# Masking the low-rank rows of a two-layer transformer choice by choice, and adding the last low-rank product in token layout

## The chip, the cores and the metric

The kernel runs on one core of a Trainium2 chip. The metric is the time of one execution on the device in microseconds (us), the median of several runs. Everything is written out by hand: five engines each have a program of their own, they wait for one another on semaphores, and nothing reorders what stands in a program.

## The reference

Two pre-norm transformer layers over 1024 tokens (4 sequences of 256) of width 256. The first layer's end and its mixture of experts play no part here. The second layer's feed-forward block is a gated unit with a low-rank correction of each matrix, chosen per token by a router with two choices `k`. Cut to what matters:

```python
rw, sel = top_k(softmax(x @ Wg.T), 2)            # two choices per token, weights rw
for k in range(2):
    e = sel[:, k]
    x1 = x @ W1.T + (A1[e] @ x) @ B1[e].T        # F = 896, rank 32, 8 experts
    x3 = x @ W3.T + (A3[e] @ x) @ B3[e].T
    x2 = silu(x1) * x3
    down = x2 @ W2.T                             # 256 wide
    a2 = (A2 @ x2)[e]                            # all 8*32 rows are computed, those of e kept
    out = out + (down + a2 @ B2[e].T) * rw[:, k]
x = x + out
```

## The kernel before

**Layout.** In the second layer's feed-forward block (`ffn1` on TensorE, and loops of the same shape on ScalarE and VectorE) tokens lie along the free dimension: a half `c` of the 1024 tokens is `C` = 512 columns. `F` is cut into `FT1` = 7 slices `f`; `it = 7*c + f` counts 14 steps. The 256 low-rank rows are `ET` = 2 tiles `et` of 128 partitions, the 256 output features `KT` = 2 tiles `ht`. Every product is made of three float32r matmuls (`three`: high times high, low times high, high times low), with a value split into a high part (ScalarE, `high`, a cast) and a low part (VectorE, `low`, a subtraction). The routing weight is multiplied in before the down products, so both choices add into one sum.

**Banks.** Over the 7 steps of a half PSUM banks 2 and 3 gather the low-rank rows of choice 0, banks 4 and 5 those of choice 1, banks 6 and 7 the down product, features by tokens. Banks 0 and 1 hold the gate and up products.

**End of a half.** TensorE makes the last step's `a2(it, 0)` (signals `ad0_mm`), then in `a2_second_and_down` `a2(it, 1)` and the down product (signals `ad1_mm`). VectorE then multiplies banks 2 to 5 with the mask of the expert chosen (`A2m<-PB,MSK`, four instructions), adds the two choices (`A2m<-A2m`), and with ScalarE splits the sum into `A2h` and `A2l`, one tile `et` after the other. `lora_up2` multiplies these with `B2` (in `ABh`, `ABl`) onto banks 6 and 7: 12 matmuls of 512 columns. ScalarE and VectorE copy one bank each to `DT1`, `to_tokens` transposes that in 8 pieces of 128x128 back to tokens by features, and `transposed_add` adds it to the residual `X`, which SP's queue sends out. This happens twice. After half 0 TensorE has other work between: `lora_down(1, ...)` ahead of and behind the down product, and the next half's first products behind `lora_up2(0)`; VectorE goes on to the masks of half 1 (`lora_masked(1, ...)`, L1233). After half 1 nothing else is left.

What sets the order are the programs as written and the semaphores; there is no planner.

Of the kernel before, what the change touches and what calls it, by code (L numbers as in the profile page):

```python
# [27 lines left out]
ALU = mybir.AluOpType  # L28
ACT = mybir.ActivationFunctionType
AX = mybir.AxisListType  # L30

B, S, H = 4, 256, 256
T = B * S
NT = T // 128
KT = H // 128
C = 512
# [42 lines left out]
def two_layers(nc, x, wqkv0, bqkv0, wqkv1, bqkv1, wo, bo, wr, w0, we, a13, w1, out):  # L79
# [5 lines left out]
    def sem(name):  # L85
        if name not in sems:
            sems[name] = ctx.enter_context(nc.semaphore(name))
        return sems[name]
# [4 lines left out]
    with ctx:  # L93
# [134 lines left out]
        def cols(c):  # L228
            return slice(c * C, (c + 1) * C)
# [25 lines left out]
        def tsl(t):  # L255
            return slice(t * 128, (t + 1) * 128)
# [261 lines left out]
        def _(act):  # L518
# [257 lines left out]
            for c in range(NC):  # L776
                for f in range(FT1):
                    it = c * FT1 + f
                    for k in range(2):
                        if k and 2 <= it + 1 < NIT1:  # L780
                            w1_high(it + 1, 0)
                        act.wait_ge(sem("x1_mm"), 2 * it + k + 1)
                        if it:
                            act.wait_ge(sem("x2m"), 2 * it + k - 1)
                        a.activation(SK[:, k, :], PB[0][:], ACT.Silu).then_inc(sem("silu1"), 1)
                        if it == 0 and k == 0:
                            router_logits(1, 1)
                            take_spread(range(6, 8))
                        if it == 0 and k == 1:

                            act.wait_ge(sem("pick"), 4)
                            act.wait_ge(sem("spread_mm"), 8)
                            widen(0, 1)
                        if it == 1 and k == 0:
                            take_spread(range(8, 16))
                        act.wait_ge(sem("x2w"), 2 * it + k + 1)
                        if it:

                            act.wait_ge(sem("ad0_mm" if k == 0 else "ad1_mm"), it)
                        high(XKh[:, k, :], XK[:, k, :], "x2_hi")  # L800
                        if it == 0 and k == 0:
                            router_exp(1)
                    act.wait_ge(sem("x2s"), it + 1)
                    high(XKh[:, 2, :], XK[:, 2, :], "x2s_hi")
                    if 2 <= it + 1 < NIT1:
                        w1_high(it + 1, 1)
                if c == 0:
                    lora_high(1, (0,))
                for et in range(ET):
                    act.wait_ge(sem("a2_sum"), ET * c + et + 1)  # L810
                    high(A2h[:, et, :], A2m[:, 0, et, :], "a2_hi")
                if c == 0:
                    lora_high(1, (1,))
                act.wait_ge(sem("d1_mm"), c + 1)
                a.activation(DT1[:, 0, cols(c)], PB[6][:], ACT.Copy).then_inc(sem("dt_act1"), 1)


        @block.vector
        def _(dve):
# [399 lines left out]
            def down_output(c):  # L1219
                dve.wait_ge(sem("d1_mm"), c + 1)  # L1220
                v.tensor_copy(DT1[:, 1, cols(c)], PB[7][:]).then_inc(sem("dt_dve1"), 1)  # L1221
# [28 lines left out]
            for c in range(NC):  # L1250
# [35 lines left out]

                    lora_low(1, (0,))

                dve.wait_ge(sem("ad1_mm"), FT1 * (c + 1))
                dve.wait_ge(sem("spread_in"), 8 * c + MASK_1)  # L1290
                def a2_low(et):
                    dve.wait_ge(sem("a2_hi"), ET * c + et + 1)
                    low(A2l[:, et, :], A2m[:, 0, et, :], A2h[:, et, :], "a2_lo")

                for et in range(ET):
                    for k in range(2):
                        v.tensor_tensor(A2m[:, k, et, :], PB[2 + 2 * k + et][:], MSK[:, et, k, 4 * c:4 * c + 4, :], ALU.mult)\  # L1297
                         .then_inc(sem("a2_masked"), 1)
                    if et:
                        a2_low(et - 1)  # L1300
                    dve.wait_ge(sem("a2_masked"), 4 * c + 2 * et + 2)
                    v.tensor_tensor(A2m[:, 0, et, :], A2m[:, 0, et, :], A2m[:, 1, et, :], ALU.add).then_inc(sem("a2_sum"), 1)  # L1302
                a2_low(ET - 1)
                if c == 0:
                    lora_low(1, (1,))
                    lora_masked(1, 0, 0)
                    lora_masked(1, 0, 1)
                    down_output(0)
                    lora_masked(1, 1, 0)
                    lora_masked(1, 1, 1)  # L1310
                else:
                    down_output(1)
            transposed_add("dt_T1", 2, 4, 4, (0, 1), "x_final")


# [1 line left out]
        def _(pe):  # L1317
# [456 lines left out]
            def ffn1():  # L1774
# [60 lines left out]
                def a2_second_and_down(it):  # L1835
                    pe.wait_ge(sem("x2_hi"), 2 * it + 2)
                    pe.wait_ge(sem("x2_lo"), 2 * it + 2)
                    a2(it, 1)
                    pe.wait_ge(sem("x2s_hi"), it + 1)
                    pe.wait_ge(sem("x2s_lo"), it + 1)  # L1840
                    for ht in range(KT):
                        wh, wl = part(it, 8 + ht)
                        last = three(PB[6 + ht][:], wh, wl, XKh[:, 2, :], XKl[:, 2, :], it % FT1 == 0, False)
                    last.then_inc(sem("ad1_mm"), 1)

                def lora_down(c, w):
# [48 lines left out]
                def dt_ready(c_):  # L1895
                    pe.wait_ge(sem("dt_act1"), c_ + 1)
                    pe.wait_ge(sem("dt_dve1"), c_ + 1)

                pe.wait_ge(sem("x_att1"), 4)
                attended(1)  # L1900
                router(1, 0)
# [21 lines left out]
                for c in range(NC):  # L1923
                    if c:
                        pe.wait_ge(sem("a_lo"), 4 * (c + 1))
                    for f in range(FT1):
                        it = c * FT1 + f
                        if it:
                            first_slot(it, c)
                        if it == FT1:  # L1930
                            to_tokens(DT1, (0,), lambda c_: 6, dt_ready, "dt_T1")
                        if it == 1:

                            pe.wait_ge(sem("centred"), 2)
                            spread(range(8, 16))
                            pe.wait_ge(sem("spread_in"), len(SPREAD))
                        if f:
                            if it == FT1 + 1:

                                pe.wait_ge(sem("x_final"), 4)  # L1940
                            a2_second_and_down(it - 1)
                        second_slot(it, c)
                        a2_first(it)
                    if c == 0:
                        lora_down(1, 0)
                    a2_second_and_down(c * FT1 + FT1 - 1)
                    if c == 0:
                        lora_down(1, 1)
                    lora_up2(c)
                to_tokens(DT1, (1,), lambda c_: 0, dt_ready, "dt_T1")  # L1950

            pe.wait_ge(sem("ident"), 1)
            attention(0)
# [80 lines left out]
```

## Time and profile before

| | us |
|---|---|
| median of 3 runs (lowest, highest) | 726.02 (725.31, 729.67) |
| profiled execution, its own time | 723.57 |
| its span in the profile | 720.2 |
| mean granted TensorE clock, share of full | 0.987 |
| PE busy | 663.8 (92%) |
| DVE busy | 372.6 (52%) |
| ACT busy | 275.8 (38%) |

The span runs from the first recorded instruction to the last; the 3.4 us around it belong to the execution but not to any engine's work. PE is TensorE, DVE VectorE, ACT ScalarE, POOL GpSimd, PEld TensorE's weight loads. TensorE's two clocks are 1.2 and 2.4 GHz; 1.00 in the column PEclk is 2.4 GHz. The engine is busy nearly throughout, so the profile is read for the places where it is not, or where it runs slowly.

### The profile page before, as it was taken

Reading aid. Unit: us, or ns where it says so; the run is one execution under the profiler, and the core shown is the slowest. Engines: PE = TensorE matmul, PEld = TensorE weight load, DVE = VectorE, ACT = ScalarE, POOL = GpSimd, SP = SyncE. Lnnn points to the kernel's source line nnn. Section 1 sums busy time; section 2 is a strip of 40 time slices with the busy share of each in tenths; the row PEclk is TensorE's granted clock in tenths of the full one; section 3 lists DMA queues with packets and bytes.
Section 4 is the critical chain, followed back from the end, with each engine's and each line's share of the span. In section 5 each row is a group of like instructions: output and inputs, shape, how many; then the busy total and the mean of one; then the engine's idle time right before and its main releaser. Section 6 shows DMA issues by size and latency. Waiting matters only on the chain. (4 is left out here: it accounts for less than half of the span.)

```text
span 720.2 us, 10964 instructions
## 1 busy us (share of the span) xinstructions
PE 663.8 (92%) x3985; PEld 484.9 (67%) x3985; DVE 372.6 (52%) x860; ACT 275.8 (38%) x489; POOL 199.8 (28%) x236
## 2 busy tenths in 40 slices
PE   7999978999989999999997999989899998899995
PEld 6656645778756666666676656667578886688873
DVE  7656654743343333333335656858934447844444
ACT  4466645333311112121213476745543333233331
POOL 6223540276102121212123023640223321223210
PEclk9999999999999999999998999999999999999997
DMA  2700047664222121221225000010102121021200
GB/s 81 223 2 2 1 186 297 262 213 143 86 81 45 29 45 31 38 38 31 30 45 189 1 2 3 23 45 0 45 5 84 44 88 44 1 88 44 74 0 29
DMA packets 20594, 48.94 MB, mean 68 GB/s; under 512 B 2368, under 2 KB 13504, under 8 KB 20544
## 3 DMA queue, kind: packets, MB, share of 16 engines
q1 hardware_dynamic: 16464, 43.11, 17.6%
q0 software_dynamic: 4080, 5.15, 4.2%
q8 instruction: 33, 0.54, 0.3%
q14 instruction: 17, 0.14, 0.1%
HBM read 37.82 MB, written 10.43 MB: 67 GB/s over the span
## 5 line engine op out<-in xcount | busy, mean ns | idle before, releaser
L385 POOL TENSOR_TENSOR W1L<-W1R,W1H 128x1024 fp32r<-128x1024 f32 (+1 forms) x28 | 52.2, 1865 | 145.1 <-ACT W1H L523 145.1
L1720 PE MATMUL PB<-WE,XGT 128*128 x184 | 82.9, 593 | 0.4 <-issue 0.4
L892 DVE TENSOR_REDUCE MX<-PB 128x2 f32<-128x512 f32 (+1 forms) x96 | 60.6, 684 | 37.2 <-PE PB L1418 37.1
L498 POOL DMA_INDIRECT total<-RY,out_row x23 | 36.0, 1564 | 154.1 <-DVE RY L1176 154.1
L723 ACT ACTIVATE RHT<-PB 128x512 f32<-128x512 f32 x23 | 13.7, 597 | 140.3 <-PE PB L1763 140.3
L620 ACT ACTIVATE P<-PB 128x512 f32<-128x512 f32 x96 | 52.1, 595 | 23.7 <-PE PB L1495 19.7
L523 ACT ACTIVATE XKh<-XK 128x512 fp32r<-128x512 f32 x42 | 26.6, 633 | 82.8 <-DVE XK L1268 81.5
L1770 PE MATMUL PB<-WE,RHT 128*128 x230 | 55.7, 389 | 0.8 <-ACT RHT L723 0.8
L1260 DVE TENSOR_TENSOR XM<-SK,PB 128x512 f32<-128x512 f32 x28 | 19.2, 686 | 71.8 <-PE PB L1324 38.0
L1720 PEld LDWEIGHTS PB<-WE,XGT 128*128 128x128 f32 x184 | 33.3, 190 | 33.8 <-issue 33.7
L1770 PEld LDWEIGHTS PB<-WE,RHT 128*128 128x128 f32 x230 | 41.8, 190 | 12.5 <-issue 7.7
L432 POOL TENSOR_SCALAR_AFFINE_SELECT P<-P 128x256 f32<-128x256 f32 x64 | 26.8, 422 | 69.1 <-ACT P L620 67.1
L1168 DVE COPY RHT<-PB 128x128 f32<-128x128 f32 x23 | 6.7, 292 | 63.4 <-PE PB L1763 63.4
L1322 PE MATMUL PB<-XKh,W1H 128*128 128x512 f32 x84 | 33.2, 396 | 3.8 <-DVE XKl L833 1.8
L833 DVE TENSOR_TENSOR XKl<-XK,XKh 128x512 fp32r<-128x512 f32 x42 | 29.1, 692 | 12.9 <-ACT XKh L523 12.4
L1324 PE MATMUL PB<-XKl,W1H 128*128 128x512 f32 x84 | 32.8, 390 | 0.0
L1323 PE MATMUL PB<-XKh,W1L 128*128 128x512 f32 x84 | 32.7, 390 | 0.0
L1322 PE MATMUL PB<-XTh,WH 128*128 128x512 f32 x80 | 31.7, 397 | 0.5 <-ACT counts L688 0.5
L385 POOL TENSOR_TENSOR WL<-WR,WH 128x768 fp32r<-128x768 f32 x10 | 18.7, 1872 | 46.2 <-ACT WH L523 46.2
L1324 PE MATMUL PB<-XTl,WH 128*128 128x512 f32 x80 | 31.4, 393 | 0.0
L1323 PE MATMUL PB<-XTh,WL 128*128 128x512 f32 x80 | 31.2, 391 | 0.0
L1103 DVE TENSOR_TENSOR HM<-SG,PB 128x512 f32<-128x512 f32 x20 | 13.7, 687 | 32.1 <-PE PB L1324 24.9
(271 smaller groups left out, 1574.7 us busy)
## 6 DMA issues: line engine op xcount, KB each, us to landing
WE<-in_we SPq DMA_DIRECT2D x16, 960.0 KB, 7.2
W1R<-in_w SPq DMA_DIRECT2D x14, 768.0 KB, 4.3
WR<-in_w SPq DMA_DIRECT2D x10, 384.0 KB, 3.9
slots<-empty SPq DMA_DIRECT2D x1, 2990.0 KB, 12.7
XG<-slots SPq DMA_DIRECT2D x23, 130.0 KB, 2.1
X<-in_x SPq DMA_DIRECT2D x4, 256.0 KB, 4.3
total<-X SPq DMA_DIRECT2D x1, 1024.0 KB, 4.7
X<-total SPq DMA_DIRECT2D x4, 256.0 KB, 3.8
```

The source lines that it names most:

```text
L385: g.tensor_tensor(dst, src, f32(hi), ALU.subtract).then_inc(sem(then), 1)
L432: g.affine_select(out=v, in_=v, compare_op=ALU.is_ge, fill=0.0, base=0, pattern=[[0, 2], [1, 128]], channel_multiplier=-1).then_inc(sem("z ...
L498: g.indirect_dma_start(out=total0, out_offset=bass.IndirectOffsetOnAxis(ap=out_row[:, i % 4:i % 4 + 1], axis=0), in_=RY[:, i % 2, :], in_o ...
L523: a.activation(dst, src, ACT.Copy).then_inc(sem(then), 1)
L620: a.activation(dst(slot), src, ACT.Exp, scale=D ** -0.5).then_inc(sem("exp"), 1)
L833: v.tensor_tensor(dst, src, f32(hi), ALU.subtract).then_inc(sem(then), 1)
L892: v.tensor_reduce(out_(slot), bank_view(PB[A_BANKS[(2 * unit + slot) % 4]][:]), axis=AX.X, op=ALU.max)\
L1322: mm(out_, wh, xh, start=start, stop=False)
L1323: mm(out_, wl, xh, start=False, stop=False)
L1324: return mm(out_, wh, xl, start=False, stop=stop)
L1720: last = mm(PB[3 * (j % 2) + n][:], XGT[:, j % 2, kt, :], cols_of(ev, kt * WGU + n * 512, 512), start=kt == 0, stop=kt == KT - 1)
L1770: last = mm(PB[7][:, 128:128 + H], RHT[:, i % 2, k, :], cols_of(before, KT * WGU + k * H, H), start=k == 0, stop=k == IT0 - 1)
```

## The change

Three things, all around the end of a half:

1. VectorE masks choice 0 (banks 2 and 3) when `ad0_mm` says that choice is complete, and choice 1 (banks 4 and 5) on a new semaphore `a2_mm`, given by the last matmul of `a2(it, 1)`. Before, all four waited for `ad1_mm`, the end of the down product. This holds for both halves.
2. In half 1 the down product ends its sum itself. ScalarE copies both of its banks to `DT1` as soon as it is complete, ahead of the high parts of the low-rank rows.
3. In half 1 `lora_up2` and `to_tokens` are replaced by `last_tokens`: 8 matmuls of `DT1` with the identity put the down product into banks 0 and 1 as tokens by features, and the low-rank product is added there in the same layout, with the low-rank rows of 128 tokens as the stationary operand and 256 columns of `B2` as the moving one: 24 matmuls of 256 columns in place of 12 of 512. Then come the same four additions to `X`.

```diff
--- before.py
+++ after.py
@@ -807,12 +807,17 @@
                 if c == 0:
                     lora_high(1, (0,))
                 for et in range(ET):
+                    if c and et == 0:
+
+                        act.wait_ge(sem("ad1_mm"), NIT1)
+                        for ht in range(KT):
+                            a.activation(DT1[:, ht, cols(1)], PB[6 + ht][:], ACT.Copy).then_inc(sem("dt_act1"), 1)
                     act.wait_ge(sem("a2_sum"), ET * c + et + 1)
                     high(A2h[:, et, :], A2m[:, 0, et, :], "a2_hi")
                 if c == 0:
                     lora_high(1, (1,))
-                act.wait_ge(sem("d1_mm"), c + 1)
-                a.activation(DT1[:, 0, cols(c)], PB[6][:], ACT.Copy).then_inc(sem("dt_act1"), 1)
+                    act.wait_ge(sem("d1_mm"), 1)
+                    a.activation(DT1[:, 0, cols(0)], PB[6][:], ACT.Copy).then_inc(sem("dt_act1"), 1)
 
 
         @block.vector
@@ -1286,19 +1291,24 @@
 
                     lora_low(1, (0,))
 
-                dve.wait_ge(sem("ad1_mm"), FT1 * (c + 1))
-                dve.wait_ge(sem("spread_in"), 8 * c + MASK_1)
                 def a2_low(et):
                     dve.wait_ge(sem("a2_hi"), ET * c + et + 1)
                     low(A2l[:, et, :], A2m[:, 0, et, :], A2h[:, et, :], "a2_lo")
 
+                def a2_masked(k, et):
+                    v.tensor_tensor(A2m[:, k, et, :], PB[2 + 2 * k + et][:], MSK[:, et, k, 4 * c:4 * c + 4, :], ALU.mult)\
+                     .then_inc(sem("a2_masked"), 1)
+
+                dve.wait_ge(sem("spread_in"), 8 * c + MASK_1)
+                dve.wait_ge(sem("ad0_mm"), FT1 * (c + 1))
                 for et in range(ET):
-                    for k in range(2):
-                        v.tensor_tensor(A2m[:, k, et, :], PB[2 + 2 * k + et][:], MSK[:, et, k, 4 * c:4 * c + 4, :], ALU.mult)\
-                         .then_inc(sem("a2_masked"), 1)
+                    a2_masked(0, et)
+                dve.wait_ge(sem("a2_mm"), FT1 * (c + 1))
+                for et in range(ET):
+                    a2_masked(1, et)
                     if et:
                         a2_low(et - 1)
-                    dve.wait_ge(sem("a2_masked"), 4 * c + 2 * et + 2)
+                    dve.wait_ge(sem("a2_masked"), 4 * c + 3 + et)
                     v.tensor_tensor(A2m[:, 0, et, :], A2m[:, 0, et, :], A2m[:, 1, et, :], ALU.add).then_inc(sem("a2_sum"), 1)
                 a2_low(ET - 1)
                 if c == 0:
@@ -1308,8 +1318,6 @@
                     down_output(0)
                     lora_masked(1, 1, 0)
                     lora_masked(1, 1, 1)
-                else:
-                    down_output(1)
             transposed_add("dt_T1", 2, 4, 4, (0, 1), "x_final")
 
 
@@ -1835,12 +1843,12 @@
                 def a2_second_and_down(it):
                     pe.wait_ge(sem("x2_hi"), 2 * it + 2)
                     pe.wait_ge(sem("x2_lo"), 2 * it + 2)
-                    a2(it, 1)
+                    a2(it, 1).then_inc(sem("a2_mm"), 1)
                     pe.wait_ge(sem("x2s_hi"), it + 1)
                     pe.wait_ge(sem("x2s_lo"), it + 1)
                     for ht in range(KT):
                         wh, wl = part(it, 8 + ht)
-                        last = three(PB[6 + ht][:], wh, wl, XKh[:, 2, :], XKl[:, 2, :], it % FT1 == 0, False)
+                        last = three(PB[6 + ht][:], wh, wl, XKh[:, 2, :], XKl[:, 2, :], it % FT1 == 0, it == NIT1 - 1)
                     last.then_inc(sem("ad1_mm"), 1)
 
                 def lora_down(c, w):
@@ -1895,6 +1903,28 @@
                 def dt_ready(c_):
                     pe.wait_ge(sem("dt_act1"), c_ + 1)
                     pe.wait_ge(sem("dt_dve1"), c_ + 1)
+
+                def last_tokens():
+                    def place(t):
+                        return PB[t // 2], (t % 2) * H
+
+                    pe.wait_ge(sem("dt_act1"), 3)
+                    for t in range(4):
+                        bank, at0 = place(t)
+                        for ht in range(KT):
+                            mm(bank[:, at0 + ht * 128:at0 + ht * 128 + 128], DT1[:, ht, C + t * 128:C + t * 128 + 128], ident[:],
+                               start=t % 2 == 0 and ht == 0, stop=False, skip_group_check=True)
+                    for et in range(ET):
+                        pe.wait_ge(sem("a2_hi"), ET + et + 1)
+                        pe.wait_ge(sem("a2_lo"), ET + et + 1)
+                        for t in range(4):
+                            bank, at0 = place(t)
+                            o = slice(1024 + et * 256, 1024 + et * 256 + H)
+                            for xa, wb in ((A2h, ABh), (A2h, ABl), (A2l, ABh)):
+                                last = mm(bank[:, at0:at0 + H], xa[:, et, tsl(t)], wb[:, o], start=False,
+                                          stop=et == ET - 1 and xa is A2l, skip_group_check=True)
+                            if et == ET - 1 and t % 2:
+                                last.then_inc(sem("dt_T1"), 1)
 
                 pe.wait_ge(sem("x_att1"), 4)
                 attended(1)
@@ -1946,8 +1976,9 @@
                     a2_second_and_down(c * FT1 + FT1 - 1)
                     if c == 0:
                         lora_down(1, 1)
-                    lora_up2(c)
-                to_tokens(DT1, (1,), lambda c_: 0, dt_ready, "dt_T1")
+                    if c == 0:
+                        lora_up2(0)
+                last_tokens()
 
             pe.wait_ge(sem("ident"), 1)
             attention(0)
```

TensorE at the very end of its program, before. The first row is the down product's last matmul, `A2h`/`A2l` are the low-rank rows, `DT_113` is `DT1`.

```order
L1324 MATMUL PB<-XKl,W1H 128x512
L1322 MATMUL PB<-A2h,ABh 128x512 [waits a2_lo,a2_hi]
L1323 MATMUL PB<-A2h,ABl 128x512
L1324 MATMUL PB<-A2l,ABh 128x512
L1322 MATMUL PB<-A2h,ABh 128x512
...
L1322 MATMUL PB<-A2h,ABh 128x512 [waits a2_lo,a2_hi]
L1323 MATMUL PB<-A2h,ABl 128x512
...
L1324 MATMUL PB<-A2l,ABh 128x512
L1351 MATMUL PB<-ident,DT_113 128x128 [waits dt_dve1,dt_act1]
L1351 MATMUL PB<-ident,DT_113 128x128 x7
```

TensorE at the same place, after.

```order
L1332 MATMUL PB<-XKl,W1H 128x512
L1915 MATMUL PB<-ident,DT_113 128x128 [waits dt_act1]
L1915 MATMUL PB<-ident,DT_113 128x128 x7
L1924 MATMUL PB<-ABh,A2h 128x256 [waits a2_lo,a2_hi]
L1924 MATMUL PB<-ABl,A2h 128x256
L1924 MATMUL PB<-ABh,A2l 128x256
L1924 MATMUL PB<-ABh,A2h 128x256
...
L1924 MATMUL PB<-ABh,A2h 128x256 [waits a2_lo,a2_hi]
L1924 MATMUL PB<-ABl,A2h 128x256
L1924 MATMUL PB<-ABh,A2l 128x256
```

The 8 products with the identity now stand ahead of the wait for the low-rank rows, which are now the stationary operand (named second).

VectorE from the last step's last low part to the first addition to `X`, before.

```order
L833 TENSOR_TENSOR XKl<-XK,XKh 128x512 [waits x2s_hi]
L1297 TENSOR_TENSOR A2m<-PB,MSK 128x512 [waits spread_in,ad1_mm]
L1297 TENSOR_TENSOR A2m<-PB,MSK 128x512
L1302 TENSOR_TENSOR A2m<-A2m 128x512 [waits a2_masked]
L1297 TENSOR_TENSOR A2m<-PB,MSK 128x512 x2
L833 TENSOR_TENSOR A2l<-A2m,A2h 128x512 [waits a2_hi]
L1302 TENSOR_TENSOR A2m<-A2m 128x512 [waits a2_masked]
L833 TENSOR_TENSOR A2l<-A2m,A2h 128x512 [waits a2_hi]
L1221 COPY DT_113<-PB 128x512 [waits d1_mm]
L1003 TENSOR_TENSOR X<-X,PB 128x256 [waits dt_T1]
L1003 TENSOR_TENSOR X<-X,PB 128x256
```

VectorE at the same place, after.

```order
L838 TENSOR_TENSOR XKl<-XK,XKh 128x512 [waits x2s_hi]
L1299 TENSOR_TENSOR A2m<-PB,MSK 128x512 [waits ad0_mm,spread_in]
L1299 TENSOR_TENSOR A2m<-PB,MSK 128x512
L1299 TENSOR_TENSOR A2m<-PB,MSK 128x512 [waits a2_mm]
L1312 TENSOR_TENSOR A2m<-A2m 128x512 [waits a2_masked]
L1299 TENSOR_TENSOR A2m<-PB,MSK 128x512
L838 TENSOR_TENSOR A2l<-A2m,A2h 128x512 [waits a2_hi]
L1312 TENSOR_TENSOR A2m<-A2m 128x512 [waits a2_masked]
L838 TENSOR_TENSOR A2l<-A2m,A2h 128x512 [waits a2_hi]
L1008 TENSOR_TENSOR X<-X,PB 128x256 [waits dt_T1]
L1008 TENSOR_TENSOR X<-X,PB 128x256
```

Three masks now stand ahead of the first sum with waits of their own, and the copy of a bank to `DT1` is gone.

ScalarE's last instructions, before.

```order
L523 ACTIVATE XKh<-XK 128x512 [waits ad1_mm,x2w]
L523 ACTIVATE XKh<-XK 128x512 [waits x2s]
L523 ACTIVATE A2h<-A2m 128x512 [waits a2_sum] x2
L815 ACTIVATE DT_113<-PB 128x512 [waits d1_mm]
```

ScalarE's last instructions, after.

```order
L523 ACTIVATE XKh<-XK 128x512 [waits ad1_mm,x2w]
L523 ACTIVATE XKh<-XK 128x512 [waits x2s]
L814 ACTIVATE DT_113<-PB 128x512 [waits ad1_mm]
L814 ACTIVATE DT_113<-PB 128x512
L523 ACTIVATE A2h<-A2m 128x512 [waits a2_sum] x2
```

Both copies to `DT1` now stand ahead of the two high parts, behind a wait for the down product.

## Rows read from the trace of the kernel before

**Rows 1.** Who waited for whom on TensorE, whole span: us, times, longest.

```profile
PE PB L1322 <- DVE A2l L833: 5.6, 3, 4.0
```

**Rows 2.** Busy time by stretch: us, PE, PEld, DVE, ACT, POOL, clock, DMA.

```profile
607.80:620.70 12.90, 10.51 (x47) 7.57 (x45) 12.79 (x21) 2.22 (x5) 0.00 (x0) 1.00 0.00 1
626.00:699.70 73.70, 73.70 (x323) 60.41 (x322) 32.58 (x49) 26.46 (x41) 19.74 (x11) 1.00 0.16 50
...
705.00:709.00 4.00, 0.22 (x1) 0.25 (x2) 3.96 (x7) 0.63 (x1) 0.00 (x0) 0.84 0.00 0
709.00:715.00 6.00, 5.24 (x12) 3.55 (x12) 1.62 (x3) 1.23 (x2) 0.00 (x0) 0.54 0.00 0
```

**Rows 3.** Timeline of TensorE, last stretch: start, us, instruction, idle before and releaser.

```profile
703.01 0.39 PE L1324 MATMUL PB<-XKl,W1H 128*128 128x512 f32 x1
...
704.40 0.39 PE L1324 MATMUL PB<-XKl,W1H 128*128 128x512 f32 x1
...
708.78 0.76 PE L1322 MATMUL PB<-A2h,ABh 128*128 128x512 f32 x1 [4.00 <-DVE A2l L833]
708.92 0.33 PEld L1323 LDWEIGHTS PB<-A2h,ABl 128*128 128x128 f32 x1
...
713.61 0.63 PE L1324 MATMUL PB<-A2l,ABh 128*128 128x512 f32 x1
...
715.12 1.06 PE L1351 MATMUL PB<-ident,DT 128*128 128x128 f32 x8 [0.88 <-DVE DT L1221]
```

**Rows 4.** Timeline of VectorE, last stretch.

```profile
700.94 1.42 DVE L833 TENSOR_TENSOR XKl<-XK,XKh 128x512 fp32r<-128x512 f32 x2
704.82 1.29 DVE L1297 TENSOR_TENSOR A2m<-PB,MSK 128x512 f32<-128x512 f32 x2 [2.47 <-PE PB L1324]
706.15 0.69 DVE L1302 TENSOR_TENSOR A2m<-A2m 128x512 f32<-128x512 f32 x1
...
707.95 0.68 DVE L833 TENSOR_TENSOR A2l<-A2m,A2h 128x512 fp32r<-128x512 f32 x1
708.55 0.69 DVE L1302 TENSOR_TENSOR A2m<-A2m 128x512 f32<-128x512 f32 x1
709.93 0.69 DVE L833 TENSOR_TENSOR A2l<-A2m,A2h 128x512 fp32r<-128x512 f32 x1 [0.70 <-ACT A2h L523]
...
715.78 1.42 DVE L1003 TENSOR_TENSOR X<-X,PB 128x256 f32<-128x256 f32 x4 [0.81 <-PE PB L1351]
```

**Rows 5.** Timeline of ScalarE: two copies out of PSUM, and the last stretch.

```profile
607.75 1.06 ACT L523 ACTIVATE AH<-PB 128x512 fp32r<-128x512 f32 x2
...
706.87 0.63 ACT L523 ACTIVATE A2h<-A2m 128x512 fp32r<-128x512 f32 x1 [5.24 <-DVE A2m L1302]
...
714.27 0.60 ACT L815 ACTIVATE DT<-PB 128x512 f32<-128x512 f32 x1 [4.37 <-PE PB L1324]
```

**Rows 6.** Timeline of TensorE: a run of 256-column matmuls, and one of float32 products.

```profile
468.94 0.39 PE L1322 MATMUL PB<-woh,XTh 128*128 128x256 f32 x1
469.16 0.28 PE L1323 MATMUL PB<-woh,XTl 128*128 128x256 f32 x1
...
471.66 0.28 PE L1324 MATMUL PB<-wol,XTh 128*128 128x256 f32 x1
...
500.21 1.95 PE L1875 MATMUL PB<-ident,wtop 128*128 128x128 f32 x16
```

**Rows 7.** Timeline around the end of half 0, TensorE and VectorE.

```profile
600.62 0.69 DVE L833 TENSOR_TENSOR AL<-PB,AH 128x512 fp32r<-128x512 f32 x1 [0.22 <-ACT AH L523]
...
602.76 1.29 DVE L1297 TENSOR_TENSOR A2m<-PB,MSK 128x512 f32<-128x512 f32 x2 [1.45 <-PE PB L1324]
...
605.90 0.68 DVE L833 TENSOR_TENSOR A2l<-A2m,A2h 128x512 fp32r<-128x512 f32 x1
...
606.73 0.47 PE L1322 MATMUL PB<-A2h,ABh 128*128 128x512 f32 x1 [1.23 <-DVE A2l L833]
...
608.72 0.47 PE L1322 MATMUL PB<-A2h,ABh 128*128 128x512 f32 x1 [0.37 <-DVE A2l L833]
```

## The prediction

> **What bounds the kernel now.** I began with who waits for whom on TensorE, since it is busy 92% of the span: its waits for the low part `A2l` come to 5.6 us in three places [rows 1], 4.0 of them at once. Then busy time by stretch: between 626.0 and 699.7 TensorE is busy for the whole 73.70 us [rows 2], so half 1 is bound by it, and anything that lets it enter half 1 earlier moves the whole of it. Behind 704.8 it is the other way round: TensorE does 0.22 us of work in the 4 us to 709.0, while VectorE is busy 3.96, and from 709 to 715 the granted clock is 0.54 of full, which is almost all at 1.2 GHz [rows 2]. The timelines name the steps. The down product's last matmul ends at 704.40 + 0.39 = 704.79 [rows 3]; the masks start 0.03 later, the low part of tile 0 is there at 707.95 + 0.68 = 708.63 and that of tile 1 at 709.93 + 0.69 = 710.62 [rows 4]. TensorE runs its 12 products from 708.78 to 713.61 + 0.63 = 714.24, first to last start in 4.83 us, so 0.44 each, where at full clock the same shape took 0.23 (704.40 less 703.01 is six of them). Then come the copies to `DT1` at 714.27 [rows 5], 8 transposes at 715.12 [rows 3], and four additions that end at 715.78 + 1.42 = 717.20 [rows 4]. Only the output transfer follows.
>
> **Half 0, masks earlier.** At the end of half 0 VectorE ends the preceding low part at 600.62 + 0.69 = 601.31 and waits 1.45 us for the down product, to 602.76 [rows 7]. Choice 0 has long been summed by then, and choice 1's last matmul stands six products ahead of the down product's end, so about 1.4 us before it: the masks need no wait. VectorE's pitch from one instruction to an independent next is 0.60 (708.55 less 707.95), from one to a dependent next 0.73 (0.69 and 0.04: 706.15 less 706.11) [rows 4]. Three masks start at 601.22, 601.82 and 602.42, the first sum at 603.15, its high part at 603.87 (0.63, [rows 5]), its low part at 604.53, the second sum at 605.13, its high part at 605.85, its low part at 606.51. Before, the two low parts started at 605.90 [rows 7] and 607.88 (0.84 ahead of the product at 608.72, as 605.90 is 0.83 ahead of 606.73). So both come 1.37 us earlier. TensorE waited 1.23 and 0.37 us for them [rows 7]; it now has no wait for the first, since its work ahead of it ends at 605.50 (606.73 less 1.23), and the second starts at 607.35 in place of 608.72. What is late next is VectorE: from 607.8 to 620.7 it is busy 12.79 of 12.90 us [rows 2] with the masks of half 1, for which TensorE waits. That chain starts behind the low part of tile 1 and moves by the same 1.37, and half 1 has no slack that would take it up. **Half 0: -1.4 us.** The new signal costs nothing on TensorE. The changed wait has nothing behind it but the masks, and what it no longer covers, the down product, is waited for by VectorE later through `d1_mm`.
>
> **Half 1, the low-rank rows.** Times as before the shift. The last low part ends at 700.94 + 1.42 = 702.36 [rows 4]. Masks of choice 0 start at 702.27 and 702.87, inside what was a wait of 2.47 us. Choice 1's last matmul ends at 703.01 + 0.39 = 703.40 [rows 3]: its first mask at 703.47, first sum at 704.20, ended at 704.89. Here the moved copies count. ScalarE takes them from 704.82; two copies out of PSUM in a row take 1.06 [rows 5], to 705.90. The high part of tile 0, ready to go at 704.92, stands behind them: 705.90 to 706.53. Low part 706.56 to 707.24, second sum 707.16 to 707.85, high part 707.88 to 708.51, low part 708.54 to 709.23. That is 1.39 us earlier than 708.63 and than 710.62. The copies cost the chain about 1.0 us; without them ahead it would be 2.4.
>
> **Half 1, TensorE.** The 8 products with the identity start about 0.12 behind the copies, at 706.02. 16 such float32 products took 1.95 us [rows 6], 0.11 each, so 8 end at about 707.05, ahead of the low part: hidden. The 24 products of 256 columns: 24 of them with a 128x128 stationary operand each started between 468.94 and 471.66 [rows 6], 0.118 on average, and each lasts 0.28. This is at full clock. Twelve from 707.39 (0.15 behind the low part, as 708.78 behind 708.63) are through at 708.8, twelve more from 709.38 have the last start at 710.72 and end at 711.00. The wait for tile 1 is thus the bound, not the matmuls. Bank 0 is complete at 710.3, and VectorE's four additions run from 710.37 to 711.79 with no stop. **End: 717.20 to 711.79, -5.4 us**, of which 1.4 are the earlier rows, about 2.7 the clock (12 products at 0.44 to 0.45 against 0.23) and the rest the copy, the transposes and the waits between them, 715.78 less 714.24, 1.5 us, less what is new.
>
> **Does the clock stay up?** Before, the engine did nothing for 4.00 us ahead of 708.78 and the stretch behind it was granted 0.54 [rows 2, 3]. Now the idle stretches are 704.79 to 706.02, 707.05 to 707.39 and 708.8 to 709.38: 1.2, 0.3 and 0.6, with work between. Around the end of half 0 TensorE waits of 1.23 and 0.37 [rows 7] left the clock at 1.00 in the stretch right behind them [rows 2]. I take it to stay up. The Trainium skill says in TensorE: Matmul & The Clock Gate, part 1, that the slow clock is the default and activity releases it; the rows agree in that it fell behind 4.00 us of idleness. The nearest bound from the other side is all 24 at 1.2 GHz, half the full rate, 0.21 to 0.24 each.
>
> **A rule against the change.** The 16 float32 products with the identity cost 0.12 each [rows 6] and the 8 transposes 1.06 us, 0.13 each [rows 3]. The Trainium skill bids in Perfetto Trace Analysis, Transposes, to use the transpose and not a standard matmul for such a step, and under Matmuls it calls larger matmuls more efficient than smaller. By the rows neither costs anything here: a standard product is as quick as a transpose, and 0.118 for 256 columns is half of 0.23 for 512.
>
> **The sum.** -1.4 and -5.4 are -6.8 us. Against the profiled execution: 723.57 - 6.8 = 716.8. That execution is 2.45 below the median of the runs shown, so against the median: 726.02 - 6.8 = **719.2**, or 0.94% faster. A measurement of this kernel can tell about 1% from no change.
>
> **Rivals.**
> - *The end of the kernel before costs less in the median than in the profile* (chance 0.22). The stretch from 705 to 709 at 0.84 puts the fall some 1.3 us ahead of 709.0 [rows 2], 3 us into a wait of 4.00, with little to spare. If its low stretch covers half of the 12 products only, 1.3 of the 2.7 us were never there to be won: 720.5; if none, 721.9. For it: that margin. Against: the idle 4.00 us follow from the program's waits, so they are there in every execution.
> - *The clock falls in the new end too* (0.12). If the idle 1.2 us and the short ones behind it are enough, 24 products at 0.21 take 5.1 us where the waits leave room for 3.6; the end is about 1.9 later: 721.1. For it: VectorE's chain leaves TensorE poor in work from 704.8 to 709.4. Against: [rows 7].
> - *Half 0's gain is eaten* (0.08): TensorE comes into half 1 earlier and then waits for something that I took to move along, weights' casts on ScalarE or POOL: 720.6. Against: no idle time at all from 626.0 to 699.7 [rows 2].
> - *The copies don't hold the high part up*, or the additions overlap better than counted (0.05): up to 1.0 more, 718.2.
> - *The change doesn't do what it says* (0.03): choice 1's signal comes no earlier in effect and the additions wait as before; 725 to 726.
> - *Slower than before* (0.02): a 256-column product pays for its weight load in full at the low clock, 0.33 for the load [rows 3] and 0.21 for the columns, 0.54 each. 12 from 707.39 end at 713.9, 12 more at 720.4, the additions at 721.2: 4.0 later, less 1.4 from half 0, 728.6. It turns slower than before from 0.43 us each on, (717.20 + 1.4 - 0.9 - 707.39) / 24. Against: [rows 6], where a load of its own for each product is hidden.
>
> **How the numbers follow.** The forecast as summed has 0.48. Range: 717.0 (the gain with no delay by the copies, 718.2, and 1.2 for the spread between medians of so few runs) to 722.3 (the end without any gain from the clock, 721.9, and a little). Left out are slower, no effect, and two rivals at once. Faster by over 1% means below 718.8: a third of the forecast's cases and most of the fourth rival, with a little from the others, 0.28. Slower by over 1%: 0.03. Within 1%: 0.69.
>
> **What would show it.** In the changed kernel's trace: VectorE's wait of 1.45 at the end of half 0 and of 2.47 at the end of half 1 gone; TensorE's wait of 1.23 gone; half 1's first products 1.4 us earlier in the span. At the end, `DT1` copies directly behind the down product, high part of tile 0 directly behind them, clock 1.00 through the 24 products, their pitch 0.11 to 0.12, a wait of about 0.6 before tile 1, and the last addition's end 0.8 us behind the last product's. Wrong would be the forecast if the clock row at the end reads 0.5, if the pitch is above 0.2, or if half 1 begins 1.4 earlier and ends no earlier.

## The result

The changed kernel takes 717.55 us in the median of 4 runs (717.34 to 718.26), the kernel before 725.66 in the same comparison (725.28 to 729.67): ratio 0.9879 with a 95% interval of 0.9851 to 0.9907. That is 8.1 us or 1.2% faster, where 6.8 us or 0.94% was forecast and "within 1%" had most of the chance; the time itself lies inside the forecast's range of 717.0 to 722.3. The profiled execution took 717.57 us with a span of 715.1.

The wait of TensorE for `A2l`, 5.6 us before [rows 1], is down to this row of the waits, whole span:

```profile
PE PB L1330 <- DVE A2l L838: 0.4, 1, 0.4
```

The end of half 0 after the change, as a timeline (start, us, instruction, idle before):

```profile
602.32 0.69 DVE L838 TENSOR_TENSOR AL<-PB,AH 128x512 fp32r<-128x512 f32 x1 [0.22 <-ACT AH L523]
602.92 1.88 DVE L1299 TENSOR_TENSOR A2m<-PB,MSK 128x512 f32<-128x512 f32 x3
...
606.23 0.69 DVE L838 TENSOR_TENSOR A2l<-A2m,A2h 128x512 fp32r<-128x512 f32 x1
...
608.22 0.69 DVE L838 TENSOR_TENSOR A2l<-A2m,A2h 128x512 fp32r<-128x512 f32 x1 [0.70 <-ACT A2h L523]
...
609.05 0.47 PE L1330 MATMUL PB<-A2h,ABh 128*128 128x512 f32 x1 [0.39 <-DVE A2l L838]
```

Absolute times are not comparable with [rows 7]: this execution is 1.70 us behind the other before the changed place is reached (602.32 against 600.62). Counted from that instruction, the first low part starts 3.91 behind it, before 5.28, and TensorE's product for tile 1 6.73 behind it, before 8.10. Both are 1.37 earlier, as summed. The waits of 1.45 (VectorE) and 1.23 (TensorE) are gone.

The end of half 1, TensorE:

```profile
704.73 0.39 PE L1332 MATMUL PB<-XKl,W1H 128*128 128x512 f32 x1
706.29 2.05 PE L1915 MATMUL PB<-ident,DT 128*128 128x128 f32 x16 [1.17 <-ACT DT L814]
...
709.49 0.28 PE L1924 MATMUL PB<-ABh,A2l 128*128 128x256 f32 x1
709.62 0.36 PE L1924 MATMUL PB<-ABh,A2h 128*128 128x256 f32 x1
709.81 0.28 PE L1924 MATMUL PB<-ABl,A2h 128*128 128x256 f32 x1
...
711.01 0.28 PE L1924 MATMUL PB<-ABh,A2l 128*128 128x256 f32 x1
```

VectorE and ScalarE there:

```profile
702.61 1.88 DVE L1299 TENSOR_TENSOR A2m<-PB,MSK 128x512 f32<-128x512 f32 x3
704.52 0.69 DVE L1312 TENSOR_TENSOR A2m<-A2m 128x512 f32<-128x512 f32 x1
705.13 0.68 DVE L1299 TENSOR_TENSOR A2m<-PB,MSK 128x512 f32<-128x512 f32 x1
706.79 0.69 DVE L838 TENSOR_TENSOR A2l<-A2m,A2h 128x512 fp32r<-128x512 f32 x1 [0.97 <-ACT A2h L523]
707.40 0.68 DVE L1312 TENSOR_TENSOR A2m<-A2m 128x512 f32<-128x512 f32 x1
708.78 0.69 DVE L838 TENSOR_TENSOR A2l<-A2m,A2h 128x512 fp32r<-128x512 f32 x1 [0.70 <-ACT A2h L523]
710.61 1.47 DVE L1008 TENSOR_TENSOR X<-X,PB 128x256 f32<-128x256 f32 x4 [1.14 <-PE PB L1924]
```

```profile
705.15 1.08 ACT L814 ACTIVATE DT<-PB 128x512 f32<-128x512 f32 x2 [3.18 <-PE PB L1332]
706.12 0.63 ACT L523 ACTIVATE A2h<-A2m 128x512 fp32r<-128x512 f32 x1
```

Busy time by stretch there (PE, PEld, DVE, ACT, POOL, clock, DMA):

```profile
705.00:706.00 1.00, 0.12 (x1) 0.00 (x0) 0.82 (x2) 0.85 (x2) 0.00 (x0) 1.00 0.00 0
706.00:708.00 2.00, 1.71 (x15) 1.71 (x16) 1.21 (x2) 0.76 (x2) 0.00 (x0) 1.00 0.00 0
708.00:710.00 2.00, 2.00 (x19) 1.97 (x18) 0.77 (x2) 0.63 (x1) 0.00 (x0) 1.00 0.00 0
710.00:712.00 2.00, 1.28 (x11) 1.08 (x10) 1.39 (x4) 0.00 (x0) 0.00 (x0) 1.00 0.00 0
```

The down product ends at 705.12, the last addition at 710.61 + 1.47 = 712.08: 6.96 us, where before it was 717.20 - 704.79 = 12.41. That is 5.45 less; 5.4 was summed. The clock stays at 1.00 and the pitch of the 256-column products is 0.12 (709.81 to 711.01, ten steps), where [rows 3] had 0.44 for 512 columns at half the clock. The high part of tile 0 stands behind the copies, which costs VectorE the wait of 0.97. Two rows are not as forecast: the 8 products with the identity are 16 instructions and take 2.05 us, and the wait of about 0.6 ahead of tile 1's products is not there (709.49, the first group's last product, is followed at 709.62).

So in the traces 1.37 + 5.45 = 6.8 us went, as summed. The runs gained 8.1. The experiments ask whether the terms are what they were taken for, and where the surplus is.

### The profile page after: what moved, and what is told of

Its sections match the earlier page's. It is cut to its first block and busy times, and to the rows that moved or that the text cites. A ratio compares the mean times of both kernels' runs of the same rounds, so it can differ in the third digit from the quotient of the medians.

```text
span 715.1 us, 11003 instructions
## 1 busy us (share of the span) xinstructions
PE 663.3 (93%) x4005; PEld 485.2 (68%) x4005; DVE 371.7 (52%) x859; ACT 276.2 (39%) x490; POOL 200.1 (28%) x236
```

## The experiments

Two lengths are read from every trace, since absolute times shift by up to 7 us between executions. *Middle*: from the place where the first mask of half 0 can start (0.60 behind the start of the preceding low part) to the end of half 1's last down product. *End*: from there to the end of the last addition. The end of the span follows 3.0 to 3.1 us behind that in all.

| kernel | middle | end | runs: median (range), ratio to before |
|---|---|---|---|
| before, first trace | 103.57 | 12.41 | |
| before again | 103.56 | 11.40 | 726.76 (724.70 to 729.93), 1.0008 [0.9988, 1.0029] |
| after | 102.20 | 6.96 | 717.55, 0.9879 [0.9851, 0.9907] |
| after again | 102.21 | 6.95 | 718.27 (716.56 to 720.93), 0.9893 [0.9870, 0.9916] |
| masks only | 102.21 | 8.20 | 722.21 (717.83 to 725.24), 0.9926 [0.9897, 0.9955] |
| token layout only | 103.55 | 8.44 | 721.52 (719.18 to 723.76), 0.9930 [0.9906, 0.9955] |
| masks in half 0 only | 102.19 | 11.63 | 724.00 (721.41 to 726.54), 0.9974 [0.9949, 0.9999] |
| before, 34 dummy products | 103.56 | 13.31 | 726.91 (723.41 to 730.17), 1.0011 [0.9987, 1.0034] |
| before, 16 dummy products | 103.54 | 10.55 | 724.15 (720.78 to 727.68), 0.9973 [0.9952, 0.9995] |
| before, 12 short products | 103.55 | 11.39 | 725.72 (722.07 to 728.49), 0.9995 [0.9976, 1.0014] |
| after, transposes | 102.18 | 6.96 | 718.96 (716.33 to 720.39), 0.9901 [0.9871, 0.9931] |
| after, split copies | 102.16 | 6.53 | 717.60 (715.38 to 722.42), 0.9883 [0.9851, 0.9915] |
| down product in tokens, half 1 | 102.86 | 6.03 | 717.27 (715.96 to 721.19), 0.9888 [0.9860, 0.9916] |
| down product in tokens, both | 102.26 | 6.02 | 719.24 (717.56 to 722.30), 0.9909 [0.9880, 0.9939] |

**The kernel before and the changed kernel again**, both unchanged.

> The kernel before, unchanged, timed against itself. The measured gain of the change was 8.1 us where the forecast summed 6.8. Theory A: the two traces' terms are right and the rest is spread between executions: ratio 1.000 within 0.3%, median 725 to 726, and its profiled execution has the low clock stretches in other places than the first one. Theory B: the end of the kernel before is usually slower than in the profiled execution: then this trace shows more than 12.4 us from the end of the last down product to the last addition.

> The changed kernel again, in the same call as the kernel before. Theory A: gain 6.5 to 7.5 us with the spread of both taken out. Theory B: gain 8 us or more again, ratio 0.989 or below.

The second trace of the kernel before has another course of the clock. The last down product on TensorE, the additions on VectorE, and the stretches:

```profile
711.00 0.39 PE L1324 MATMUL PB<-XKl,W1H 128*128 128x512 f32 x1
...
721.38 1.41 DVE L1003 TENSOR_TENSOR X<-X,PB 128x256 f32<-128x256 f32 x4 [0.81 <-PE PB L1351]
```

```profile
712.00:715.00 3.00, 0.00 (x0) 0.00 (x0) 2.97 (x6) 0.63 (x1) 0.00 (x0) 1.00 0.00 0
715.00:718.00 3.00, 2.62 (x6) 2.15 (x7) 1.53 (x3) 0.63 (x1) 0.00 (x0) 0.52 0.00 0
718.00:722.00 4.00, 2.90 (x15) 1.96 (x13) 1.31 (x3) 0.60 (x1) 0.00 (x0) 0.93 0.00 0
```

The clock falls again ahead of the 12 products, but it is back at full for the second half of them, so the end takes 11.40 us in place of 12.41. This is the opposite of theory B. Two traces further down with the same wait (masks in half 0 only, 12 short products) also have the low clock for the first half of the 12 products alone, so the end of 12.41 is the exception among four and 11.4 to 11.6 the usual one. The whole span of this execution is 725.8 against 720.2, and the surplus lies ahead of half 0's end (609.37 against 602.76 for the first masks), where the programs are the same; the mean granted clock is 0.976 against 0.987. Theory A's ratio of 1.000 holds, its gain of 6.5 to 7.5 doesn't hold well: the changed kernel's ratio of 0.9893 is 7.8 us, just short of theory B's 8, with an interval from 6.1 to 9.4 that holds both.

**The masks alone.**

```diff
-                dve.wait_ge(sem("ad1_mm"), FT1 * (c + 1))
+                dve.wait_ge(sem("ad0_mm"), FT1 * (c + 1))
+                for et in range(ET):
+                    a2_masked(0, et)
+                dve.wait_ge(sem("a2_mm"), FT1 * (c + 1))
...
-                    a2(it, 1)
+                    a2(it, 1).then_inc(sem("a2_mm"), 1)
```

> Only the masks are taken choice by choice (both halves); the end of half 1 is as before otherwise. If the clock stays up because TensorE now idles only 1.6 us ahead of the 12 products: half 0 gives 1.4, the low-rank rows come 2.4 us earlier, the 12 products save 2.6 by the clock, less a wait of 0.5 for the second tile: 5.5 to 6 us, most of the whole change. Rival: the clock falls all the same: 1.4 + 2.4 = 3.8 us.

Its end, TensorE's waits and one stretch of the clock:

```profile
711.93 0.47 PE L1327 MATMUL PB<-A2h,ABh 128*128 128x512 f32 x1 [1.63 <-DVE A2l L833]
713.92 0.47 PE L1327 MATMUL PB<-A2h,ABh 128*128 128x512 f32 x1 [0.36 <-DVE A2l L833]
```

```profile
712.00:714.00 2.00, 1.64 (x7) 1.06 (x8) 1.07 (x2) 0.63 (x1) 0.00 (x0) 1.00 0.00 0
```

The wait is 1.63 us in place of 4.00, and each group of products, six of 512 columns, is done in under 2 us at full clock. The end takes 8.20 us: 4.2 less than in the first trace before and 3.2 less than in the second. With 1.36 in the middle that is 4.6 to 5.6; the runs give 5.4 (0.9926, an interval from 3.3 to 7.5), a little under the 5.5 to 6 expected. That interval doesn't exclude the rival's 3.8; the clock in the trace does. The rows alone account for 2.4 of the end's gain, as the wait shows (1.63 for 4.00); the rest, 1.8 or 0.8, is the clock.

**The token layout alone**, with the masks behind the down product.

```diff
-                    lora_up2(c)
-                to_tokens(DT1, (1,), lambda c_: 0, dt_ready, "dt_T1")
+                    if c == 0:
+                        lora_up2(0)
+                last_tokens()
...
                 dve.wait_ge(sem("ad1_mm"), FT1 * (c + 1))
```

> Only the end of half 1 in token layout, with the copies to DT1 ahead; masks wait for the down product as before. If the 8 products with the identity keep the clock up: products at 708.8 and 710.8 in the old times, last addition at 713.2: 4.0 us. Rival: clock at 1.2 GHz for a part of the 24 products: 2.3 us. If the terms of the change simply add, this and the kernel with masks alone sum to 6.8; if the clock is counted in both, they sum to 9 or more.

```profile
708.75 2.05 PE L1910 MATMUL PB<-ident,DT 128*128 128x128 f32 x16 [1.18 <-ACT DT L814]
711.57 0.36 PE L1919 MATMUL PB<-ABh,A2h 128*128 128x256 f32 x1 [0.77 <-DVE A2l L838]
```

Its end takes 8.44 us, 3.97 less than 12.41, as expected with the clock up: the products with the identity split the idle time into 1.18 and 0.77. Against the first trace before, the two ends save 4.2 and 4.0, and together 5.45; with the 1.4 of half 0 the two kernels sum to about 9.5, where terms that add would give 6.8. So the clock is counted in both: either half of the change keeps it up, and the second then brings only its own 1.2 to 1.5 us.

**Masks in half 0 only**, the edit against the kernel with masks alone.

```diff
-                dve.wait_ge(sem("ad0_mm"), FT1 * (c + 1))
+                dve.wait_ge(sem("ad1_mm" if c else "ad0_mm"), FT1 * (c + 1))
```

> Early masks at the end of half 0 only. From the first mask's place there to the end of half 1's down product 1.36 us less, as in the traces with early masks in both (102.20 against 103.56); the end of half 1 as before or 0.2 longer (the order of masks and sums is the new one). Gain 1.2 to 1.4 us. Theory that the surplus over the forecast sits in half 1's beginning: 2.5 or more.

```profile
710.97 0.76 PE L1327 MATMUL PB<-A2h,ABh 128*128 128x512 f32 x1 [4.25 <-DVE A2l L833]
...
713.24 0.63 PE L1329 MATMUL PB<-A2l,ABh 128*128 128x512 f32 x1
...
714.99 0.40 PE L1329 MATMUL PB<-A2l,ABh 128*128 128x512 f32 x1
```

Middle 102.19, that is 1.4 us less than before; end 11.63, 0.23 above the second trace before, the low clock again in the first half of the products only (0.63 long, then 0.40). Both are as expected. The runs' 0.9974 is 1.9 us with an interval from 0.1 to 3.7, which holds the 1.2 to 1.4 and doesn't exclude 2.5; the trace does.

**The clock alone, 34 and 16 dummy products.**

```diff
                     a2_second_and_down(c * FT1 + FT1 - 1)
+                    if c:
+                        keep_warm(16, PB[0])
                     lora_up2(c)
```

> The kernel before with 34 products of the identity with itself put into TensorE's idle time ahead of the last low-rank products of half 1; their output is overwritten. It changes nothing but the clock. From the last down product's end to the last addition it was 12.41 us in the first trace before and 11.40 in the second, 6.95 after. Theory clock: the 12 products run at 2.4 GHz and the stretch takes 10.4 to 10.6 us, as the kernel with early masks gave 8.2 with rows 2.4 earlier. Rival, the clock is no part of it: 11.4 to 12.4 as before. If the dummies outlast the wait, the products start late and the stretch shows it.

> As the kernel before with 34 dummy products, but 16 of them: 34 took 7.75 us where 3.7 were meant, since each float32 product is two instructions of 0.11 us, so 16 take 3.7 us and end with the wait. Theory clock: the 12 low-rank products at 0.23, from the last down product's end to the last addition 10.4 us in place of 11.4 to 12.4. Rival: no change. Time outside the span: 2.4 us as with 34, where the kernel before has 2.4 or 3.4.

With 34:

```profile
707.39 7.75 PE L1359 MATMUL PB<-ident 128*128 128x128 f32 x68
714.90 0.48 PE L1322 MATMUL PB<-A2h,ABh 128*128 128x512 f32 x1
```

The dummies outlasted the wait and held the first low-rank product up by 3.4 us, so this run's end says nothing on the clock's worth; it showed that 34 such products are 68 instructions. With 16:

```profile
711.46 3.73 PE L1359 MATMUL PB<-ident 128*128 128x128 f32 x32
715.62 0.47 PE L1322 MATMUL PB<-A2h,ABh 128*128 128x512 f32 x1 [0.42 <-DVE A2l L833]
...
717.61 0.47 PE L1322 MATMUL PB<-A2h,ABh 128*128 128x512 f32 x1 [0.38 <-DVE A2l L833]
```

The end takes 10.55 us. So keeping the clock up, with nothing else changed, is worth 1.86 us against the first trace before and 0.85 against the second. It is not the full 2.7 that the prediction took from the pitches, in part because at full clock the second group waits for its rows (0.38).

**Twelve short products more** (bfloat16), for the time outside the span.

```diff
+                    if c:
+                        for _ in range(12):
+                            mm(PB[0][:, 0:128], identb, identb, start=True, stop=True)
                     lora_up2(c)
```

> The kernel before with 12 bfloat16 products more in TensorE's idle time ahead of the last low-rank products, under 1 us of work, as many matmuls more as the change adds to TensorE's program; output overwritten. Theory: the time outside the span goes with the length of TensorE's program, so it is 2.4 us in every run here and the kernel gains about 0.7 us. Rival: it goes with the end of the schedule (which engine ends last), then 3.4 in two runs of three as before.

A run's time less its span, over all runs of the three calls:

| kernel | runs | runs with over 3 us outside | others |
|---|---|---|---|
| before | 76 | 47, on average 3.39 | 2.41 |
| masks only, masks in half 0 only | 19 | 15, 3.4 | 2.3 to 2.5 |
| after | 10 | 0 | 2.44 |
| token layout only | 6 | 0 | 2.45 |
| 34, 16 dummy products | 22 | 0 | 2.3 to 2.4 |
| 12 short products | 12 | 0 | 2.30 |
| the four kernels shown further down | 24 | 0 | 2.1 to 2.6 |

The clock in the end of the kernel with 12 short products:

```profile
716.00:718.00 2.00, 2.00 (x5) 1.63 (x6) 0.98 (x2) 0.63 (x1) 0.00 (x0) 0.50 0.04 8
```

The twelve products, 0.84 us of work, don't keep it up. The end of this kernel's schedule is that of the kernel before (11.39), and still no run has the longer time outside. So it is not the schedule's end that decides. Every kernel here with more matmuls in TensorE's program is without it, every one with the old number has it in more than half of its runs. That fits the theory on the program's length, but doesn't show it: no kernel tried a longer program on another engine. What happens in that microsecond the profile doesn't show. Mean spans of the two groups of the kernel before are the same (723.26 and 723.18), so it is an addition. It is worth 0.6 us in the mean (3.02 against 2.44). The ratio of this kernel, 0.9995 with an interval from 0.9976 to 1.0014, neither shows nor excludes that; the gain of 0.7 us expected there is not seen.

**Transposes in place of the products with the identity**, and **one copy moved to VectorE**. In these two kernels the low-rank products are added onto what transposes wrote, and that sum comes out as another than the reference's; why, the runs don't show. So their times speak only on what bounds the end.

```diff
-                            mm(bank[:, ...], DT1[:, ht, ...], ident[:], start=t % 2 == 0 and ht == 0, stop=False, ...)
+                            nc.tensor.transpose(bank[:, ...], DT1[:, ht, ...], ident[:])
```

> The changed kernel with real transposes of DT1 in place of the products with the identity (which took 2.05 us, 16 instructions, where 8 were counted at 0.9). Theory: the transposes take 1.06 us, the first low-rank products start 0.5 us earlier, but the second tile's rows set the end: stretch 6.95 as after, time as after. Rival: the end is bound by TensorE, then 0.5 to 1.0 us less. The low-rank products are added onto what the transposes wrote, which may not add up as with products.

```profile
708.49 1.09 PE L1915 MATMUL PB<-ident,DT 128*128 128x128 f32 x8 [1.18 <-ACT DT L814]
709.83 0.35 PE L1924 MATMUL PB<-ABh,A2h 128*128 128x256 f32 x1 [0.24 <-DVE A2l L838]
...
711.82 0.36 PE L1924 MATMUL PB<-ABh,A2h 128*128 128x256 f32 x1 [0.34 <-DVE A2l L838]
```

The transposes take 1.09 us in place of 2.05, and TensorE waits 0.24 and 0.34 instead: the end stays at 6.96. With the transposes the end is set by the low-rank rows, not by TensorE.

```diff
-                        for ht in range(KT):
-                            a.activation(DT1[:, ht, cols(1)], PB[6 + ht][:], ACT.Copy)...
+                        a.activation(DT1[:, 0, cols(1)], PB[6][:], ACT.Copy)...
...
+                    if et and c:
+                        dve.wait_ge(sem("ad1_mm"), NIT1)
+                        v.tensor_copy(DT1[:, 1, cols(1)], PB[7][:])...
```

> As the kernel with transposes, and the second copy to DT1 moved from ScalarE to VectorE behind its last mask, so that the first high part waits for one copy and not for two. Expected: high part 0.5 us earlier, low parts 0.4 earlier, end of the stretch at 6.5 in place of 6.95. Rival: VectorE's copy pushes its low part by as much, 6.95.

Its end takes 6.53 us, 0.43 less, as expected. The copies' place on ScalarE is what holds the chain, and half of it can be had back.

**The down product itself in token layout**, in half 1, then in both.

```diff
-                        last = three(PB[6 + ht][:], wh, wl, XKh[:, 2, :], XKl[:, 2, :], it % FT1 == 0, it == NIT1 - 1)
+                        for t in range(4):
+                            at0 = (t % 2) * H
+                            for n, (xa, wb) in enumerate(((XKh, W1H), (XKh, W1L), (XKl, W1H))):
+                                last = mm(PB[6 + t // 2][:, at0:at0 + H], xa[:, 2, tsl(t)], wb[:, it % 2, 1024:1024 + H], ...)
```

> The changed kernel, with half 1's down product itself made in token layout (512-column products become twice as many of 256 columns in all 7 steps), so that the copies to DT1 and the products with the identity go. The first high part no longer waits for the copies: end of half 1 6.05 us in place of 6.96. Each of 7 steps has 12 products at 0.114 to 0.12 in place of 6 at 0.228: 0 to 0.5 us more. Net 0.4 to 0.9 us less than after. Rival: 256-column products cost more in the steps than the end gives back.

> The same in both halves: the end of half 0 loses its transposes, 0.9 us of TensorE, and VectorE's copy, 0.6 us in the chain that bounds it there; 7 more steps with 12 products. Net 0.6 to 1.0 less than with half 1 alone at 0.114 per product, 0.1 to 0.5 at 0.12. Rival: TensorE's waits for VectorE grow by what the transposes gave, then only the 0.6 or nothing.

```profile
702.80 0.28 PE L1852 MATMUL PB<-W1H,XKh 128*128 128x256 f32 x1
...
704.11 0.28 PE L1852 MATMUL PB<-W1H,XKl 128*128 128x256 f32 x1
```

With half 1 alone the end takes 6.03 us, 0.93 less than after, as expected. But the middle is 0.66 longer, where 0 to 0.5 was expected: a down product of 12 products of 256 columns takes 11 steps of 0.119 (702.80 to 704.11) where six of 512 took 0.228 each, 0.06 more for each of seven steps, which is 0.4 of the 0.66. Net 0.3, under the 0.4 to 0.9 expected. In both halves the middle is back at 102.26, so the end of half 0 gives 0.6 more, while half 0's steps, which lie ahead of the middle, should cost about the same again (an estimate, since times ahead shift between executions). By the traces that is at best a few tenths. The runs (717.27 and 719.24, ratios 0.9888 and 0.9909, intervals overlapping with 0.9893) don't tell them from the changed kernel. No version tried beats it beyond what can be measured.

## Why the prediction was partly wrong

- **Half 0, -1.4 us: right.** 1.3 to 1.4 in every pair of traces, and alone in the kernel with masks in half 0 only. It carried through half 1 whole, as the busy 73.70 us [rows 2] said.
- **The low-rank rows 1.4 us earlier, held up by the copies: right.** The low part of tile 1 starts 3.66 behind the down product's end in the changed kernel (708.78 less 705.12), before 5.14 [rows 3, 4]: 1.48 earlier. The estimate put the copies' cost at about 1.0 us; without them, in the kernel whose down product is in token layout in half 1, the end is 0.93 shorter, and the kernel with half of them moved got 0.43.
- **The clock stays up: right.** 1.00 in all stretches. The dummy products show the clock as a cause by themselves: 0.85 to 1.86 us, where the prediction's breakdown of the 5.4 has about 2.7, too much. Its 5.4 itself comes from start times and not from this term. What the prediction missed besides is that the two parts of the change share this gain.
- **The price of the products with the identity: wrong, without effect.** The row "x16" at 500.21 [rows 6] was taken for 16 products. It is 8: each float32 product is two instructions, as 34 that became 68 show. So a product costs 0.24 and not 0.12, twice a transpose, and the prediction's remark that a standard product is as quick as a transpose falls. The Trainium skill's bid to use the transpose (Perfetto Trace Analysis, Transposes) agrees with the trace: 1.09 us against 2.05. That it had no effect is luck: the doubled price used up the forecast wait of 0.6, the first group's last product starts at 709.49 and the second tile's first at 709.62, 0.15 behind its rows (708.78 + 0.69), so nothing was left over.
- **The additions, -5.4 for the end: right**, 5.45 against the same trace.
- **Standing to the median: the step that failed.** The sum was made against one execution, 723.57, and carried over to a median unchanged, 726.02 less 6.8, with nothing for what a run's time contains beside the places changed. The first rival went the other way from the result and let the gain only shrink: in three of four traces with the long wait the end is indeed 0.8 to 1.0 us shorter, as that rival held, so the traces alone would give 5.8 to 6.8, and 5.8 more often. But the runs gained more, 8.1 and 7.8. Of the difference 0.6 us is found: the time outside the span, of which the front part of this text said that it belongs to no engine's work, and which no term contained. It was 3.4 in the profiled execution before and 2.5 in the one after. With it the sum is 6.4 to 7.4. That leaves 0.7 to 1.7 us between it and 8.1. The means of all runs (726.2 over 76, 718.1 over 10) differ by 8.1 with about 0.9 either way, so the upper end of the sum fits the runs and the lower doesn't. If the traced lengths hold in every run, the rest lies ahead of the change: middle and end taken off the mean spans leave 606.5 us for the changed kernel and 607.2 to 608.2 for the one before, and 606.2 to 608.3 over all eleven kernels that are alike up to there, so it is no larger than their scatter. Mean granted clocks differ too, 0.982 before and 0.989 after, in part by the end's own low stretch. Whether more than chance is in the rest stays open.

The forecast of "within 1%" fell with that step: 6.8 us lay 0.5 below the bound of 1%, and the sum's precision of a few tenths did not extend to what the runs contain beside it. In the list of chances, the 0.03 for slower by over 1% had nothing behind it either: the slowest rival's 728.6 is 0.4% slower.

## What to carry to other kernels

Where an engine idles long ahead of a burst at the program's end, two gains hide in one: the rows that come earlier, and the clock that the shorter wait leaves up; part a change accordingly, since the second is had only once. Price an instruction from a row only after counting how many instructions one line of code makes. And for a change of about 1% the place where it acts is to be measured between two events of one execution, where it repeated within 0.1 us, while whole executions of the same kernel lay 7 us apart.

## What the runs showed of the hardware

- A float32 product of 128x128 with the identity is two instructions of 0.11 us on TensorE; a transpose of the same tile is one.
- Matmuls of 256 columns with a stationary operand of their own start every 0.114 to 0.12 us at full clock, those of 512 every 0.228: as quick to 5% per column.
- The time of an execution outside its span fell into two groups about 1 us apart, around 2.4 and 3.4, and the larger one occurred only in kernels with the shorter program on TensorE (62 of 95 runs, 0 of 74 in the others).
- A wait of TensorE of 4.0 to 4.3 us was followed by a granted clock of 1.2 GHz in all three traces with nothing else in it; for how long differed, six products in two of them and all twelve in the third.
